# One block of weighted sums, a new order of the steps, and split stores in an audio tower kernel

## The chip, the core and the metric

The kernel runs on one core of one Trainium2 chip. The metric is device time in microseconds, from one launch to its end. Before the change it took 1077.6 us in the median of three runs (1076.0 to 1078.02).

## What is computed

Sixty-four sequences of 256 tokens with 192 features go through three layers; the output has 127 rows of 192 numbers for each sequence.

```python
# 1: windows of four tokens, stride two, pooled by a learned score
A = tanh(x @ W.T + b);  score = A @ V
w = softmax(score[windows]);  h = (w * x[windows]).sum(1) @ P.T + pb       # 127 rows
# 2: attention in a latent space of rank 64, 12 heads of 16 features
z = layernorm(h);  lat = z @ basis.T
s[h] = lat @ head_mats[h] @ lat.T / 8;  v = z @ value_w.T + vb
h = h + softmax(s) @ v
# 3: a feed-forward layer with 8 experts (2 chosen by a grouped router) and a shared one
z = layernorm(h)
h = h + sum_e cw[e] * (silu(z @ w1[e].T) * (z @ w3[e].T)) @ w2[e].T + shared(z)
```

## The kernel before, in words

All five engines have a list of their own, written out by hand, and meet through semaphores. The first two layers are one software pipeline over the 64 batches: `walk` calls `step(it)` on every engine for `it` = 0 to `LAST` - 1 = 78, and a step does a part of many batches at once. `scores(1, it - 9)` in TensorE's step, for instance, is the second third of the heads for batch `it - 9`. The order of calls in a step is the order on that engine; a step's number means something only within one engine, and what ties the engines together is which batch each has reached.

For one batch n the way is as follows. SyncE loads the transposed tokens `xT` (`load_tokens`, two buffers) and the overlapping windows `wins` (`load_frames`, 384 KB, two buffers). TensorE makes the token layer in two halves (`token_layer`, `tok_b`), ScalarE the tanh, VectorE the scores (`score_token`); SyncE shifts these by one row (`shift_scores`), VectorE and ScalarE make the window weights, and GpSimd multiplies and adds the windows (`weigh`, `halve`, `pool_up`). Two transposes and a product give row h (`pooled_transposes`, `pooled_layer`, `pool_b`). After the first norm come `first_transposes`, `latent_layer`, and in thirds of four heads `queries`, `max_scores` (an exact row maximum in fp16 before the real scores) and, once the queries and the maxima have been spread by SyncE into `q_a` and `q_b` (`spread_hi` four transfers, `spread_lo` two, `spread_max` one, `spread_latent` one), `scores` into `s_bank`. ScalarE takes the exponential into `probs` (`exps`, line 618; `probs` lives in the tile `stage`, as does `ctxT`). `weighted(u, n)` (line 1260) makes the weighted sums of a third: four heads, each with 17 columns (16 features and the sum of the weights), each in a 32-column group of the array of its own, in fp32. Each of its matmuls is two records in the trace. After the third third the context is copied by ScalarE (`copy_ctxT`), transposed (`attention_transposes`, line 1271), scaled and added by VectorE; the second norm, its transposes (line 1124) and the gate's logits end the pipeline. `max_transpose` (line 1194) turns the 24 columns of row maxima. Almost all other matmuls go through the helper of line 1113, so that they are told apart by their tiles.

In the first steps, work for the weights is put between: `make_heads`, `split_attn`, `split_heads`, `measure` on VectorE, two all-reduces on GpSimd (lines 379 and 497, the second at `it` = 4), three large loads on SyncE (lines 334 to 338, into the free end of `z2T`), and the splitting of the weights into high and low halves in steps 6 to 11 (`HI_SPLITS` on ScalarE, `LO_SPLITS` on VectorE).

The third layer goes over 16 groups of four batches, 9 experts each, and accumulates into `res`. After the last expert of a group SyncE stores it: `out<-res`, one transfer of 127 partitions by four batches, 381 KB (line 362).

## Time and profile before

| | |
|---|---|
| median of 3 runs | 1077.6 us (1076.0 to 1078.02) |
| the profiled execution itself | 1077.6 us |
| its span | 1075.8 us |
| PE busy | 988.9 us, 92 % |
| DVE busy | 801.8 us, 75 % |
| ACT busy | 695.8 us, 65 % |
| POOL busy | 570.4 us, 53 % |
| mean TensorE clock granted | 0.983 |

The span is what the profiler saw between the first and the last instruction or transfer; the profiled execution's own time is 1.8 us longer, for what lies around it. PE is TensorE, PEld its weight loads, DVE VectorE, ACT ScalarE, POOL GpSimd, and SPq SyncE's queue of issued transfers. Times inside the trace count from the start of the span. A matmul's busy time goes from its start to its modelled end, so successive matmuls overlap; what one costs on the path is the distance to the next one's start.

### The profile page before, as it was taken

To read this page: it belongs to the slowest core of one execution; us is meant where nothing else is said; L and a number is where in the kernel's file an instruction comes from. 1 tells how busy PE (TensorE), PEld (TensorE's weight loads), DVE (VectorE), ACT (ScalarE), POOL (GpSimd) and SP (SyncE) were. 2 spreads that over 40 slices of the span, in tenths; PEclk is the share of its full clock that TensorE was granted. 3 is DMA by queue.
4 is the path that set the end of the run, shared out by engine and by line. 5 is a ranking of instruction groups with operands and counts; after the bars stand their busy time and mean duration, and the time that the engine had idled before them with its cause. 6 is when DMAs were issued, how large, how long until landed. Compare 5 with 4: busy or idle time off the path is not lost.

```text
span 1075.8 us, 27231 instructions
## 1 busy us (share of the span) xinstructions
PE 988.9 (92%) x8608; PEld 685.3 (64%) x8608; DVE 801.8 (75%) x2549; ACT 695.8 (65%) x1722; POOL 570.4 (53%) x964
## 2 busy tenths in 40 slices
PE   2569999999999999999998899999999999999991
PEld 2457677787787777778765445556555565565651
DVE  5457888888888888888887399777677777776772
ACT  0157888889888889989998544444444444544441
POOL 2375666777776676776753434434444344443440
PEclk9999999999999999999999799999999999999996
DMA  7244555555555555555533010000000000000000
GB/s 246 82 112 128 136 152 142 156 146 151 156 146 148 150 146 151 152 149 150 144 90 88 15 21 14 7 21 21 22 20 18 18 18 20 20 20 21 20 18 18
DMA packets 87277, 92.84 MB, mean 86 GB/s; under 512 B 32640, under 2 KB 78304, under 8 KB 86880
## 3 DMA queue, kind: packets, MB, share of 16 engines
q1 hardware_dynamic: 87136, 91.10, 31.7%
q8 instruction: 72, 1.18, 0.5%
q14 instruction: 69, 0.57, 0.2%
HBM read 43.79 MB, written 6.24 MB: 47 GB/s over the span
## 4 chain that ended last, share of the span: by engine, by line
PE 75%; DVE 8%; DMA 4%; SPq 4%; issue 3%; ACT 3%; POOL 0%; ACTq 0%; DVEq 0%; POOLq 0%
PE tok_b L1113 15%; PE s_bank L1113 12%; PE pool_b L1113 9%; PE max_b L1113 8%; PE lat_b_ L1113 7%; PE q_bank L1113 6%; PE ctx_b L1260 5%; PE ctx_b L1113 4%; PE turn_b L1113 4%; DMA q_b<-max_hlT 3%; SPq L307 2%; PE pool_b L1158 2%; DVE res L981 2%; PE turn_b L1271 2%; SPq L315 1%
## 5 line engine op out<-in xcount | busy, mean ns | idle before, releaser
L479 POOL TENSOR_TENSOR q_b<-q_b,q_a 128x254 f16<-128x254 f32 x288 | 186.4, 668 | 259.2 <-ACT q_a L670 258.6
L670 ACT ACTIVATE q_a<-q_b 128x254 f16<-128x254 f32 x288 | 115.7, 415 | 111.0 <-DVE q_b L969 111.0
L898 DVE TENSOR_REDUCE row_max<-max_b 127x4 f32<-127x508 f32 x192 | 130.5, 680 | 58.3 <-PE max_b L1113 57.9
L1113 PE MATMUL tok_b<-w_tok_s,xT 96*128 96x192 f32 (+1 forms) x512 | 123.8, 370 | 29.4 <-DMA xT<-in_x_t 25.8
L618 ACT ACTIVATE stage<-s_bank,exp_scale 127x508 f32<-127x508 f32 x192 | 129.6, 675 | 7.3 <-PE s_bank L1113 6.0
L969 DVE SCALAR_TENSOR_TENSOR q_b<-lat_b_,inner_scale,q_a 128x254 f32<-128x254 f32 x144 | 62.7, 477 | 89.5 <-ACT q_a L659 89.2
L659 ACT ACTIVATE q_a<-tok_b,power 128x508 f32<-128x508 f32 x72 | 49.2, 683 | 107.0 <-PE tok_b L1113 107.0
L1113 PEld LDWEIGHTS tok_b<-w_tok_s,xT 96*128 96x128 f32 (+1 forms) x512 | 89.5, 208 | 43.3 <-issue 23.1
L387 POOL TENSOR_TENSOR wins<-wins,win_e 127x768 f32<-127x768 f32 x64 | 93.8, 1465 | 11.7 <-ACT win_e L533 11.7
L1113 PE MATMUL s_bank<-q_a,lat_a 128*127 128x508 f16 x192 | 78.3, 408 | 11.9 <-DMA q_b<-max_hlT 5.8
L891 DVE TENSOR_TENSOR q_lows<-q_bank,q_pair 128x254 f16<-128x254 f32 x192 | 79.9, 416 | 11.5 <-ACT q_pair L598 8.8
L1260 PE MATMUL ctx_b<-stage,vals 127*17 127x127 f32 x1536 | 80.0, 279 | 0.3 <-ACT stage L618 0.3
L598 ACT ACTIVATE q_pair<-q_bank 128x254 f16<-128x254 f32 x192 | 71.8, 374 | 6.6 <-PE q_bank L1113 4.6
L1113 PE MATMUL max_b<-lat_d,q_pair 128*127 128x254 f16 x384 | 74.5, 275 | 1.2 <-ACT q_pair L598 0.6
L969 DVE SCALAR_TENSOR_TENSOR q_b<-s_bank,inner_scale,q_a 128x254 f32<-128x254 f32 x144 | 62.8, 477 | 17.0 <-PE s_bank L1113 16.7
L1113 PE MATMUL s_bank<-q_b,lat_b 128*127 128x508 f16 x192 | 73.2, 381 | 0.0
L419 POOL TENSOR_TENSOR vpe<-mv,eps 127x2 f32<-127x2 f32 x68 | 13.3, 195 | 112.6 <-DVE mv L954 110.5
L397 POOL TENSOR_TENSOR half<-wins 127x384 f32<-127x384 f32 x64 | 64.9, 1014 | 7.7 <-issue 7.1
L1113 PE MATMUL q_bank<-lat_a,head_hi 128*128 128x127 f16 x384 | 64.4, 221 | 0.0
L1113 PE MATMUL q_bank<-lat_a,head_lo 128*128 128x127 f16 x384 | 64.0, 220 | 0.0
L1113 PEld LDWEIGHTS max_b<-lat_d,q_pair 128*127 128x127 f16 x384 | 51.4, 138 | 16.8 <-ACT q_pair L598 3.2
L1113 PE MATMUL tok_b<-z2T,w_hi 128*128 128x508 f16 x216 | 59.2, 382 | 0.0
(185 smaller groups left out, 3049.1 us busy)
## 6 DMA issues: line engine op xcount, KB each, us to landing
wins<-in_x SPq DMA_DIRECT2D x64, 384.0 KB, 3.5
q_a<-q_pair SPq DMA_DIRECT2D x256, 95.2 KB, 2.2
xT<-in_x_t SPq DMA_DIRECT2D x64, 192.0 KB, 3.0
q_b<-q_lows SPq DMA_DIRECT2D x128, 95.2 KB, 2.2
out<-res SPq DMA_DIRECT2D x16, 381.0 KB
z2T<-in_w SPq DMA_DIRECT2D x2, 1728.0 KB, 8.9
q_pair<-z2T SPq DMA_DIRECT2D x32, 63.5 KB, 2.3
score<-score SPq DMA_DIRECT2D x64, 1.0 KB
```

The costliest lines, as they stand in the source:

```text
L387: pool.tensor_tensor(wins[0:P, n % 2, :, :], wins[0:P, n % 2, :, :], win_e[:, n % 2, :].unsqueeze(2).to_broadcast([P, PL, D]), ALU.mult).t ...
L397: pool.tensor_tensor(half[:], wins[0:P, n % 2, 0:2, :], wins[0:P, n % 2, 2:4, :], ALU.add).then_inc(s["half_done"], 1)
L479: pool.tensor_tensor(inner_lo[:, half_, part], inner[:, half_, part], inner_hi[:, half_, part], ALU.subtract).then_inc(s["inner_lo_done"], 1)
L598: act.activation(q_pair[:, n % 2, u * 2 * P:(u + 1) * 2 * P], q_bank[:, 0:2 * P], ACT.Copy).then_inc(s["q_hi"], 1)
L618: act.activation(probs[:, (n + u) % 2, :], s_bank[0:P, 0:UW], ACT.Exp, scale=exp_scale[0:P, :]).then_inc(s["exp_done"], 1)
L659: act.activation(silu[:, half_, :], banks[half_][:, 0:TB * P], ACT.Silu, scale=power[:, W1:W1 + 1]).then_inc(s["silu_done"], 1)
L670: act.activation(inner_hi[:, half_, part], inner[:, half_, part], ACT.Copy).then_inc(s["inner_hi_done"], 1)
L891: dve.tensor_tensor(q_lows[:, n % 2, cols], q_bank[:, 0:2 * P], q_pair[:, n % 2, cols], ALU.subtract).then_inc(s["q_lo"], 1)
L898: dve.tensor_reduce(row_max[:, n % 2, :].rearrange("p (a q) -> p q a", a=2)[:, 2 * u:2 * u + 2, :], max_bank[0:P, 0:UW].rearrange("p (q a ...
L969: dve.scalar_tensor_tensor(inner[:, half_, part], banks[2 + half_][:, part], inner_scale[:], silu[:, half_, part], ALU.mult, ALU.mult).the ...
L1113: return pe.matmul(out_, lhsT, rhs, start=start, stop=stop)
L1260: last = pe.matmul(ctx_bank[32 * h:32 * h + HV, u * P:(u + 1) * P], vals[:, n % 2, u * U + h, :], probs[:, (n + u) % 2, h * P:(h + 1) * P] ...
```

## The change

1. The three thirds of `weighted` become one call, which waits for all three exponentials and increments `ctx_psum` once a batch. `probs` has four buffers instead of two; `exps`, `copy_ctxT` and `value_copy` wait for the new counts.
2. `max_hl` is 128 columns wide, zeroed once, and `max_transpose` turns all 128 of them.
3. The order of calls and their batch offsets in `step` are new on all engines. On SyncE the rows of the maxima go out directly behind the query transfers, the frames behind them.
4. `LAST` is 78 steps; the opening of the third layer moves by a place.
5. A store goes out as 112 rows and 15 rows. The last group is stored in two halves of two batches, the second of them after its last accumulation.

```diff
-LAST = B + 15
+LAST = B + 14
...
-        max_hl = sb("max_hl", [P, 2, 2 * NH], F16)
+        max_hl = sb("max_hl", [P, 2, 128], F16)
...
-        probs = stage[0:P, 0:2 * UW].rearrange("p (a n) -> p a n", a=2)
+        probs = stage[0:P, 0:4 * UW].rearrange("p (a n) -> p a n", a=4)
...
@@ sync @@
             def step(it):
-                load_tokens(it)
-                spread_hi(it - 8)
-                spread_lo(it - 8)
-                load_frames(it - 1)
-                spread_max(it - 8)
-                spread_latent(it - 7)
-                shift_scores(it - 1)
+                spread_lo(it - 12)
+                spread_max(it - 12)
+                load_frames(it - 6)
+                load_tokens(it - 2)
+                shift_scores(it - 5)
+                spread_latent(it - 11)
+                spread_hi(it - 11)
...
+            def store(first, count):
+
+                for rows in (slice(0, 112), slice(112, P)):
+                    sp.dma_start(out[first:first + count, rows, :].rearrange("b p d -> p b d"),
+                                 res[rows, first:first + count, :]).then_inc(s["stored"], 16)
+
+            for g in range(NG - 1):
 
                 sp.wait_ge(s["acc_done"], E * (g + 1) + NG)
-                sp.dma_start(out[TB * g:TB * g + TB, :, :].rearrange("b p d -> p b d"),
-                             res[:, TB * g:TB * g + TB, :]).then_inc(s["stored"], 16)
+                store(TB * g, TB)
                 copy_last_block(NG + 3 + g)
-            sp.wait_ge(s["stored"], 16 * NG)
+            for half_ in range(2):
+                sp.wait_ge(s["last_acc"], half_ + 1)
+                store(B - TB + 2 * half_, 2)
+            sp.wait_ge(s["stored"], 2 * 16 * (NG + 1))
...
@@ scalar, exps @@
-                    if n >= 1 or u >= 2:
-                        act.wait_ge(s["ctx_psum"], NU * n + u - 1)
-                    act.activation(probs[:, (n + u) % 2, :], s_bank[0:P, 0:UW], ACT.Exp,
+                    if n >= 2 or n == 1 and u:
+                        act.wait_ge(s["ctx_psum"], n if u else n - 1)
+                    act.activation(probs[:, (NU * n + u) % 4, :], s_bank[0:P, 0:UW], ACT.Exp,
...
@@ tensor @@
-                    pe.transpose(lat16[0:2 * NH, 0:P], max_hl[:, n % 2, :], eye16[0:P, 0:P]).then_inc(s["maxT_psum"], 1)
+                    pe.transpose(lat16[:, 0:P], max_hl[:, n % 2, :], eye16[0:P, 0:P]).then_inc(s["maxT_psum"], 1)
...
-            def weighted(u, n):
-
-                if on(n):
-                    pe.wait_ge(s["exp_done"], NU * n + u + 1)
-                    if u == 0:
-                        pe.wait_ge(s["val_done"], n + 1)
-                        if n >= 1:
-                            pe.wait_ge(s["ctxT_copied"], n)
-                    for h in range(U):
-                        last = pe.matmul(ctx_bank[32 * h:32 * h + HV, u * P:(u + 1) * P],
-                                         vals[:, n % 2, u * U + h, :], probs[:, (n + u) % 2, h * P:(h + 1) * P],
-                                         start=True, stop=True, tile_position=(0, 32 * h))
+            def weighted(n):
+
+                if on(n):
+                    pe.wait_ge(s["exp_done"], NU * (n + 1))
+                    pe.wait_ge(s["val_done"], n + 1)
+                    if n >= 1:
+                        pe.wait_ge(s["ctxT_copied"], n)
+                    for u in range(NU):
+                        for h in range(U):
+                            last = pe.matmul(ctx_bank[32 * h:32 * h + HV, u * P:(u + 1) * P], vals[:, n % 2, u * U + h, :],
+                                             probs[:, (NU * n + u) % 4, h * P:(h + 1) * P],
+                                             start=True, stop=True, tile_position=(0, 32 * h))
                     last.then_inc(s["ctx_psum"], 1)
...
             def step(it):
+                max_transpose(it - 9, (s["lat_lo"], it - 8), (s["z1T_copied"], it - 8), (s["maxT_copied"], it - 10))
...
+                pooled_transposes(it - 5, (s["h_copied"], it - 6), (s["pooledT_copied"], it - 6))
+                weighted(it - 10)
+                max_scores(1, it - 8)
...
+                scores(0, it - 9)
...
-                weighted(0, it - 9)
-                scores(2, it - 9)
...
-                weighted(1, it - 9)
-                pooled_transposes(it - 4, (s["h_copied"], it - 5), (s["pooledT_copied"], it - 5))
-                weighted(2, it - 9)
-                token_layer(0, it)
...
-                scores(0, it - 8)
```

How the lists of the engines move shows in three places. The first is TensorE in the middle of the walk. `ctx_b` are the weighted sums, `lat_b_<-eye,max_hl` is the transposition of the maxima, `s_bank` the scores, `q_bank` the queries, `max_b` the maxima products. Before:

```order
L1194 MATMUL lat_b_<-eye,max_hl 24x127
L1260 MATMUL ctx_b<-stage,vals 17x127 x4
L1113 MATMUL s_bank<-q_a,lat_a 127x508
L1113 MATMUL s_bank<-q_b,lat_b 127x508
L1113 MATMUL max_b<-lat_d,q_pair 127x254 x2
L1124 MATMUL turn_b<-eye,z 128x127 x3
...
L1260 MATMUL ctx_b<-stage,vals 17x127 x4
L1158 MATMUL pool_b<-eye_s,pooled 128x127 x2
L1260 MATMUL ctx_b<-stage,vals 17x127 x4
```

and with the change:

```order
L1203 MATMUL lat_b_<-eye,max_hl 128x127
L1122 MATMUL s_bank<-q_a,lat_a 127x508
L1122 MATMUL s_bank<-q_b,lat_b 127x508
L1122 MATMUL turn_b<-gate_hl,z2T 127x16 x3
...
L1133 MATMUL turn_b<-eye,z 128x127 x3
L1167 MATMUL pool_b<-eye_s,pooled 128x127 x2
L1269 MATMUL ctx_b<-stage,vals 17x127 x12
L1122 MATMUL max_b<-lat_d,q_pair 127x254 x2
```

Three groups of four matmuls, each with wide operations on both sides, have become one of twelve; the transposition of the maxima is no longer beside one of them, and is wide.

The second place is SyncE at the start. `z2T<-in_w` are the loads of w1, w3 (1728 KB each) and w2 (864 KB), `xT` the tokens of one batch, `wins` its frames. Before:

```order
L270 DMA stage<-in_core 128x64
L277 DMA xT<-in_x_t 96x2x256
L334 DMA z2T<-in_w 128x3456
L277 DMA xT<-in_x_t 96x2x256
L286 DMA wins<-in_x 128x768
L293 DMA score<-score 127x2
L336 DMA z2T<-in_w 128x3456
L277 DMA xT<-in_x_t 96x2x256
```

and with the change:

```order
L270 DMA stage<-in_core 128x64
L335 DMA z2T<-in_w 128x3456
L337 DMA z2T<-in_w 128x3456
L277 DMA xT<-in_x_t 96x2x256
L339 DMA z2T<-in_w 128x1728
L277 DMA xT<-in_x_t 96x2x256 x3
L293 DMA score<-score 127x2
L286 DMA wins<-in_x 128x768
```

The first tokens stand behind two of the three weight loads, and the first frames behind the tokens of four batches.

The third place is GpSimd at the start. `amax_all<-amax` is an all-reduce; an `ISA` row without tiles beside it belongs to switching between the all-reduce and the ordinary operations. Before:

```order
L379 ISA
L379 ISA amax_all<-amax 128x4
L387 ISA
L387 TENSOR_TENSOR wins<-wins,win_e 127x768
...
L387 TENSOR_TENSOR wins<-wins,win_e 127x768
L497 ISA
L497 ISA amax_all<-amax 128x3
L397 ISA
L397 TENSOR_TENSOR half<-wins 127x384
```

and with the change:

```order
L388 ISA
L388 ISA amax_all<-amax 128x4
L506 ISA amax_all<-amax 128x3
L396 ISA
L396 TENSOR_TENSOR wins<-wins,win_e 127x768
L406 TENSOR_TENSOR half<-wins 127x384
```

The second all-reduce now follows the first, before any frames are weighed, and two of the four switching rows are gone.

## Rows read from the trace of the kernel before

**Rows 1.** The page: its first line

```profile
span 1075.8 us, 27231 instructions
```

**Rows 2.** Two stretches: length, busy PE, PEld, DVE, ACT, POOL, clock, DMA share, GB/s

```profile
115.60:530.80 415.20, 411.45 (x4334) 324.39 (x4329) 344.64 (x1275) 372.06 (x1020) 293.35 (x511) 1.00 0.57 149
...
608.70:1056.30 447.60, 441.63 (x3158) 261.56 (x3156) 336.30 (x907) 213.65 (x433) 189.10 (x300) 1.00 0.07 18
```

**Rows 3.** Timeline of TensorE: token tiles 12 and 63, first score product 63

```profile
115.65 0.43 PE L1113 MATMUL tok_b<-w_tok_s,xT 96*128 96x192 f32 x1
...
530.81 0.43 PE L1113 MATMUL tok_b<-w_tok_s,xT 96*128 96x192 f32 x1
...
590.88 0.40 PE L1113 MATMUL s_bank<-q_a,lat_a 128*127 128x508 f16 x1
```

**Rows 4.** The same, one step in the walk: start, us, operation

```profile
300.73 0.23 PE L1194 MATMUL lat_b_<-eye,max_hl 127*24 127x127 f16 x1
...
301.10 0.43 PE L1113 MATMUL s_bank<-q_a,lat_a 128*127 128x508 f16 x1
301.37 0.38 PE L1113 MATMUL s_bank<-q_b,lat_b 128*127 128x508 f16 x1
...
302.14 0.22 PE L1113 MATMUL q_bank<-lat_a,head_lo 128*128 128x127 f16 x1
...
303.00 0.41 PE L1260 MATMUL ctx_b<-stage,vals 127*17 127x127 f32 x8
303.34 0.92 PE L1113 MATMUL tok_b<-w_tok_s,xT 96*128 96x192 f32 x4
...
305.10 0.38 PE L1113 MATMUL s_bank<-q_a,lat_a 128*127 128x508 f16 x1
305.31 0.38 PE L1113 MATMUL s_bank<-q_b,lat_b 128*127 128x508 f16 x1
...
308.74 0.23 PE L1194 MATMUL lat_b_<-eye,max_hl 127*24 127x127 f16 x1
```

**Rows 5.** The same, the second group of weighted sums in short windows

```profile
302.29 0.30 PE L1260 MATMUL ctx_b<-stage,vals 127*17 127x127 f32 x4
...
302.41 0.29 PE L1260 MATMUL ctx_b<-stage,vals 127*17 127x127 f32 x4
302.63 0.43 PE L1158 MATMUL pool_b<-eye_s,pooled 127*128 127x127 f32 x2
```

**Rows 6.** Waits from 115.6 to 530.8: engine, total us, times, longest

```profile
ACT z1T L569 <- PE lat_b_ L1124: 22.7, 51, 0.4
ACT stage L627 <- PE ctx_b L1260: 15.2, 51, 0.6
...
PE s_bank L1113 <- DMA q_b<-max_hlT: 2.9, 6, 0.7
...
SPq L307 <- ACT q_pair L598: 35.3, 44, 1.5
```

**Rows 7.** Timeline of SyncE's issues: a frame transfer

```profile
309.39 0.60 SPq L286 DMA_DIRECT2D wins<-in_x  x1
```

**Rows 8.** The start: a stretch, and timeline rows of TensorE and GpSimd

```profile
8.00:16.00 8.00, 2.90 (x8) 2.42 (x8) 5.13 (x9) 0.47 (x1) 0.00 (x0) 1.00 1.02 336
...
11.60 2.90 PE L1113 MATMUL tok_b<-w_tok_s,xT 96*128 96x192 f32 x8 [11.60 <-DMA xT<-in_x_t]
...
52.77 0.98 POOL L397 TENSOR_TENSOR half<-wins 127x384 f32<-127x384 f32 x1 [7.13 <-issue]
...
58.97 0.69 PE L1113 MATMUL tok_b<-w_tok_s,xT 96*128 96x192 f32 x1 [3.79 <-DMA xT<-in_x_t]
```

**Rows 9.** The end: last issue, the stretch behind it, a transfer's time to land

```profile
1056.33 0.23 SPq L362 DMA_DIRECT2D out<-res  x1
...
1057.20:1075.00 17.80, 0.00 (x0) 0.00 (x0) 0.00 (x0) 0.00 (x0) 0.00 (x0) 0.50 0.07 22
...
q_pair<-z2T SPq DMA_DIRECT2D x32, 63.5 KB, 2.3
```

More of the change, by code:

```diff
@@ L483, in step @@
                 second_lo(it - 13)
-                second_shift(it - 7)
-                halve(it - 3)
-                variance(it - 6)
-                power_of(it - 6)
-                first_shift(it - 6)
-                pool_up(it - 3)
-                first_hi(it - 6)
-                first_lo(it - 6)
-                weigh(it - 2)
+                variance(it - 8)
+                power_of(it - 8)
+                first_shift(it - 8)
+                first_hi(it - 8)
+                first_lo(it - 8)
+                weigh(it - 5)
+                second_shift(it - 8)
+                halve(it - 5)
+                pool_up(it - 5)
                 if is_number(it, FFN_MAX):
@@ L512, in _ @@
                     pool.wait_ge(s["ranks_started"], started)
-            for n in range(2, NE * NG):
+            for n in range(1, NE * NG):
                 inner_los(n, n % 2)
@@ L1091, in gate_part @@
                     then(dve.tensor_tensor(choice[:], masked, norm.to_broadcast([P, B, E]), ALU.mult))
+            accumulate(0, 0, E, 0)
             gate_part(0)
@@ L1355, in step @@
             def step(it):
+                max_transpose(it - 9, (s["lat_lo"], it - 8), (s["z1T_copied"], it - 8), (s["maxT_copied"], it - 10))
+                scores(2, it - 10)
+                gate_layer(it - 14, (s["res_done"], it - 11), (s["z2T_copied"], it - 14), (s["logits_copied"], it - 15))
+                token_layer(1, it - 1)
+                max_scores(0, it - 8, vals_before=it - 9)
+                queries(1, it - 8)
+                second_transposes(it - 13, (s["logits_copied"], it - 14), (s["res_done"], it - 11), (s["z2T_copied"], it - 14))
```

120 lines of the change are left out of this document (54 added, 66 removed).

## The prediction

> **What bounds the kernel now.** I began with the page and the stretches. The span of 1075.8 us [rows 1] falls into five parts [rows 2, 3]: the start, until token tile 12 at 115.65; the steady walk over the batches, 51 steps to token tile 63 at 530.81; the walk running empty, until the last score product starts at 590.88 and the last transposed rows are copied at about 608.7; the feed-forward part; and a last stretch with no engine busy at all. In the walk TensorE is busy 411.45 of 415.20 us at full clock. A step lasts 415.2 / 51 = 8.14 us on average, and an undisturbed one 8.01 (300.73 to 308.74 for the transposed maxima [rows 4]); so 0.13 a step is disturbance, of which TensorE's own waits for `max_hlT` are a part [rows 6]. Of the other engines I read only what they wait [rows 6]: ScalarE (22.7 + 15.2) / 51 = 0.74 us a step, so its work fills 7.40; and SyncE, which issues eleven transfers a step, 35.3 / 51 = 0.69, so 7.45. VectorE and GpSimd wait longer. TensorE is the bound, and the next two stand 0.7 us behind it.
>
> Then the order of starts inside one step [rows 4], since a busy TensorE is not yet a working one. A narrow matmul of 17 columns costs more than its stream wherever it meets wide ones. The 508 columns of a score product take 0.21 (305.10 to 305.31), so the 127 of a query matmul take 0.05 to 0.06, but from the last of these to the first weighted sum it is 0.15 (302.14 to 302.29): 0.09 extra at the way in. Inside a group, the second four start 0.12 after the first four [rows 5], while from these second four to the next wide operation it is 0.22 (302.41 to 302.63): 0.10 extra at the way out. The first score product behind a group then holds the next one for 0.27 (301.10 to 301.37), against 0.21 elsewhere: another 0.05. This is paid three times a step, and the 24-column transposition of the maxima shares the first of the three ways in.
>
> **The change, part by part.**
>
> *Weighted sums in one piece.* The same twelve matmuls (24 records) now follow each other, behind one pair of transposes and ahead of a maxima product, and the transposition of the maxima is 128 columns wide. Before: first group with the transposition, 0.37 from 300.73 to 301.10 and the way in, 0.46; second and third, 302.14 to 303.34, less 0.06 for the query and 0.27 for the two transposes (0.37 from 302.63 to 303.00, less a way in), 0.87; slow successors twice, 0.11. Sum 1.44. After: 0.09 in, 5 x 0.12 + 0.22 for six fours, 0.05 for one successor, 0.06 for the transposition as an ordinary one: 1.02. So 0.42 a step, and 8.01 becomes 7.59. What no row shows is the seam between two groups without anything between them. Its bounds are 0.12, as inside a group, and 0.34 for a whole group, what one costs alone (303.00 to 303.34), which would give 0.09 + 3 x 0.34 + 0.11 = 1.22, so only 0.22 less, and 7.79. I take 0.12: the inner seam, too, puts new weights into the same columns, so it is the nearest row.
>
> The Trainium skill ("TensorE: Matmul & The Clock Gate", Part 3, What overlaps and what doesn't) says that a weight load overlaps matmuls in flight only where its row group differs. All of these use the same 127 rows, so by that rule each seam would expose a load, and the sum would go towards the upper bound; the inner seam of 0.12 hides nearly all of it.
>
> *The schedule dealt anew.* I put the measured lengths one behind the other in the new order, with 7.59 a step. ScalarE needs 7.40 of it, SyncE 7.45, so their slack falls from 0.7 to 0.19 and 0.14, but no wait of TensorE follows by itself: exponentials end some 0.9 ahead of the weighted sums that now want all three, the context copy some 0.5 ahead of its transposes, the query copies 0.4 or more ahead of the maxima products. The fourth buffer for the exponentials is what lets the third one run ahead. The 0.13 of disturbance I keep: less slack to catch up in, but the maxima rows no longer queue behind 384 KB of frames, which is the wait that TensorE shows. Steady part: 51 x 0.42 = **21.4 us less**.
>
> *The start.* SyncE now issues both 1728 KB weight copies ahead of token tile 0 (order, second place). At about 336 GB/s [rows 8] 3.5 MB take 10.5 us; the first tile started at 11.60 and should start at 20 to 22. That isn't lost whole. GpSimd stands for 7.13 us behind its second all-reduce, and works on frames again at 52.77; token tile 6 waits for this until 58.97 [rows 8]. Now the two all-reduces are adjacent, with nothing to switch between them (order, third place): the second one waits for VectorE's last weight maximum, which by my placing ends at some 43, and 0.4 and 7.1 later, about 51, the frames of batch 0 can be weighed. Frames 2, scores and their shift follow, and token tile 6 comes near 59 again. From there to tile 12 the steps took 9.4 us each; all attention work now stands one step further back, so less of it falls into these, which also carry the splitting of weights. I take **4 us less**, with bounds of 10 less (one such step wholly saved) and 10 more (the whole delay of the first tile kept).
>
> *Running empty.* Score product 63 comes one step later, but further on in the order: it starts 1.8 us behind its step's first token matmul now (303.34 to 305.10 [rows 4]) and will start 1.3 ahead of it (0.43 + 0.39 + 0.22 + 0.29 for a score product, the context transposes, a maxima product and the latent layer between them). At the 7.29 us that these steps take, (60.1 - 1.8) / 8, that is 9 x 7.29 - 1.3 = 64.3 instead of 60.1, 4.2 more. From there to the last transposed rows there is one step fewer of the short kind (about 2 us each). **2.2 us more**, bounds -4 and +6. The feed-forward part, 447.6 us, has the same matmuls and products; its first accumulation and one row of the opening move by a place, which I cost at nothing because either order hands VectorE the same list before the router's ranks.
>
> *The stores.* The last engine work ends at 1056.3, and the last store, issued at 1056.33, is written until the end: 19.5 us [rows 9], at 22 GB/s and 0.07 of the sixteen DMA engines, which is one of them. 127 rows are evidently not dealt out, while 128 or 64 rows are. Now the last two batches alone remain, in 112 rows and 15. Two issues at 0.64 (with the gap, as the wide ones of [rows 7]) and 2.3 to land, as a 64-row copy [rows 9]: 3.6. If the 15 rows went to one engine, their 30 packets at 17.8 / (4 x 127) = 0.035 would add 1.1. **16 us less**, bounds 13 and 17. The other stores are covered by matmuls; if they weren't, nothing would wait for them either before the end.
>
> The Trainium skill ("DMA: Bandwidth & Descriptors", Why a DMA increments its semaphore by 16 and not by 1) gives the engines as the largest number up to 16 that divides the outer dimension: 1 for 127, 16 for 112, 15 for 15. By it the 1.1 us above do not arise; the one engine for 127 rows agrees with the 0.07.
>
> **Sum.** -21.4 - 4 + 2.2 - 16 = -39.2. The profiled execution took 1077.6 us itself, which is also the median of the runs: **1038.4 us**.
>
> **The rivals.**
>
> *Seams.* Each group inside the block costs 0.34 after all: 7.79 a step, 0.22 x 51 = 11.2 less instead of 21.4, **1049 us**. For it: four-column-group work has never been seen longer than eight records. Against: the inner seam. A start at its late bound, 14 us worse than taken, lands near the same time. 0.20.
>
> *No shorter step.* The gaps around the groups are waits for exponentials and not a matter of narrow against wide, or the tighter loops through ScalarE give back what TensorE gains. Then only start, end and stores remain: **1060 us**. For it: the busy view can't tell a gap of 0.1 from work, and each group does wait for an exponential. Against: the way out costs as much, and there is nothing to wait for there. 0.12. The Trainium skill ("TensorEngine Tiling (Array Packing)", Key Properties) says that a change of tiling mode drains the engine; the 0.15 against 0.06 agrees, and this is why the rival gets no more.
>
> *A second wait in SyncE's list: slower.* The rows of the maxima now stand directly behind the query transfers, so SyncE arrives there sooner, within some 0.2 us of ScalarE's copy by my placing. If the copy is late by 0.6 (about the length of one exponential), that wait comes on top of the 0.69 for the query copies, since everything behind it moves too: 7.45 + 0.69 + 0.6 = 8.74, 0.6 above today, 51 x 0.6 = 30.6 more, **1090 us**. It decides from 8.5 a step on, where 0.39 x 51 = 20 us have eaten what start, end and stores gain. Against: SyncE's first wait would shrink as the second grows. 0.05.
>
> **The numbers.** The forecast has 0.62, and alone would reach from 1030 to 1045. Seams 0.20, no shorter step 0.12, slower 0.05, and 0.01 for a sum that comes out at nothing. About 0.2 % is what a measurement of this kernel can tell from no change (2.2 us). Range 1027 to 1057: at the low end the early bound of the start, a seam of 0.10 and less disturbance; at the high end the seams and half of the next rival. Faster 0.94, same 0.01, slower 0.05.
>
> **What would show it.** Weighted sums as one block of 24 records, 0.75 to 0.85 long; steps of 7.5 to 7.6, with TensorE busy over 98 % of the walk; SyncE's and ScalarE's waits down by 0.4 a step. First token matmul at 20 to 22, the sixth tile near 59. No store wait over 5 us at the end. Wrong would be: a step above 7.8, a new top row of TensorE waiting for ScalarE's exponentials or for `max_hlT`, or token tile 12 later than 120.

## The result, and the profile after

The changed kernel takes **1070.8 us** in the median of nine runs, beside 1076.0 for the kernel before on the same chip: a ratio of 0.9943, with a 95 % interval of 0.9924 to 0.9962. It is faster by 0.6 % where I had forecast 3.6 %. One of the nine runs, 1626.7 us at a mean granted clock of 0.618, was in a slow state and is not in the ratio. The profiled execution took 1069.1 us, and its span is 8.5 us shorter than that of [rows 1]. Tables below show the spans of profiled executions, where parts can be added up.

The page's first line, and the walk and the feed-forward part as stretches of the kernel after (columns as in [rows 2]):

```profile
span 1067.3 us, 27245 instructions
...
108.22:536.09 427.87, 390.27 (x4336) 337.72 (x4333) 346.69 (x1275) 376.98 (x1022) 298.78 (x513) 1.00 0.55 145
614.77:1063.40 448.63, 442.91 (x3155) 261.52 (x3153) 335.78 (x905) 213.61 (x433) 189.81 (x300) 0.99 0.07 18
```

The timeline of TensorE after, the rows that answer to [rows 3] and [rows 8] (token tiles 0, 6, 12, 63, and score product 63):

```profile
21.36 0.98 PE L1122 MATMUL tok_b<-w_tok_s,xT 96*128 96x192 f32 x2 [21.36 <-DMA xT<-in_x_t]
...
60.45 0.56 PE L1122 MATMUL tok_b<-w_tok_s,xT 96*128 96x192 f32 x2 [1.16 <-DVE score L829]
...
108.22 0.54 PE L1122 MATMUL tok_b<-w_tok_s,xT 96*128 96x192 f32 x2
...
536.09 0.71 PE L1122 MATMUL tok_b<-w_tok_s,xT 96*128 96x192 f32 x3
...
600.40 0.43 PE L1122 MATMUL s_bank<-q_a,lat_a 128*127 128x508 f16 x1 [1.27 <-DMA q_b<-max_hlT]
```

| part | before | after | difference | forecast |
|---|---|---|---|---|
| start, to token tile 12 | 115.65 | 108.22 | -7.4 | -4 |
| walk, 51 steps | 415.16 | 427.87 | **+12.7** | **-21.4** |
| running empty, to score product 63 and to the last `z2T` | 77.9 | 78.7 | +0.8 | +2.2 |
| feed-forward, to the issue of the last store (after: of the first of its four pieces) | 447.7 | 448.7 | +1.0 | 0 |
| behind that issue | 19.5 | 3.8 | -15.6 | -16 |

One row is off, by 34 us. TensorE was busy all but 3.8 us of the walk before; after, it is idle for 37.6 of it. The waits of the kernel after from 108.22 to 536.09 name what it is idle for. (The first row is ScalarE, which waits for TensorE in its turn; a wait of PE and one of its weight loads, PEld, can be the same time, so the rows don't add up.)

```profile
ACT stage L625 <- PE s_bank L1122: 38.0, 33, 2.3
...
PE s_bank L1122 <- DMA q_b<-q_lows: 23.2, 14, 2.3
PEld s_bank L1122 <- DMA q_b<-max_hlT: 22.0, 22, 1.7
...
PE s_bank L1122 <- DMA q_b<-max_hlT: 14.3, 17, 1.4
```

TensorE's rows all name transfers that SyncE issues, and a transfer of the low queries lands 2.2 us after its issue in either kernel (median from 200 to 500), so the question is when they were issued. Here is SyncE's timeline for one step before (start, us for the issue itself):

```profile
309.39 0.60 SPq L286 DMA_DIRECT2D wins<-in_x  x1
310.04 0.69 SPq L322 DMA_DIRECT2D q_b<-max_hlT  x1
310.77 0.49 SPq L299 DMA_DIRECT2D lat_b<-lat_a  x1
311.31 0.63 SPq L293 DMA_DIRECT2D score<-score  x1
311.98 0.79 SPq L277 DMA_DIRECT2D xT<-in_x_t  x1
313.48 2.40 SPq L307 DMA_DIRECT2D q_a<-q_pair  x4
315.93 1.28 SPq L315 DMA_DIRECT2D q_b<-q_lows  x2
```

and after:

```profile
322.26 0.40 SPq L286 DMA_DIRECT2D wins<-in_x  x1
322.71 0.42 SPq L277 DMA_DIRECT2D xT<-in_x_t  x1
323.18 0.65 SPq L293 DMA_DIRECT2D score<-score  x1
323.87 1.66 SPq L299 DMA_DIRECT2D lat_b<-lat_a  x1
325.57 2.52 SPq L307 DMA_DIRECT2D q_a<-q_pair  x4
328.14 1.24 SPq L315 DMA_DIRECT2D q_b<-q_lows  x2
329.43 0.69 SPq L322 DMA_DIRECT2D q_b<-max_hlT  x1
330.17 0.40 SPq L286 DMA_DIRECT2D wins<-in_x  x1
```

Two things matter here. Before, there is a hole of 0.71 us between 312.77 and 313.48: SyncE waits for the query copy (35.3 us in all, [rows 6]). After, the rows stand wall to wall, and even this quiet step, without a wait, lasts 330.17 - 322.26 = 7.91 us, more than the 7.59 that I gave TensorE. And the same transfer, the latent rows, takes 1.66 us to issue instead of 0.49, while frames and tokens take 0.40 and 0.42 instead of 0.60 and 0.79. The same eleven transfers in another order make a longer list: over the whole walk the issues add up to 7.85 us a step instead of 6.97, without the short gaps between them, and SyncE still waits 18.0 us in all, 0.35 a step, where it waited 36.6. My first question was what an issue's length depends on.

The last two views show two other terms. TensorE's timeline after: two transposes, the block of weighted sums, and what follows:

```profile
312.86 0.39 PE L1167 MATMUL pool_b<-eye_s,pooled 127*128 127x127 f32 x2
313.17 0.85 PE L1269 MATMUL ctx_b<-stage,vals 127*17 127x127 f32 x24
313.95 0.32 PE L1122 MATMUL max_b<-lat_d,q_pair 128*127 128x254 f16 x1
```

The block costs 313.95 - 313.17 = 0.78 us, where 5 x 0.12 + 0.22 = 0.82 was forecast. The end, where 19.5 us stood [rows 9]:

```profile
1063.46 1.76 SPq L363 DMA_DIRECT2D out<-res  x4
...
1064.20:1067.00 2.80, 0.00 (x0) 0.00 (x0) 0.00 (x0) 0.00 (x0) 0.00 (x0) 0.83 0.52 139
```

Four issues stand there, not two: both halves of the last group go out back to back, the last piece at 1064.76.

### The profile page after: what moved, and what is told of

It reads as the page before. It is cut to its first block, busy times and chain, and to the rows that moved or that the text cites. A ratio compares the mean times of both kernels' runs of the same rounds, so it can differ in the third digit from the quotient of the medians.

```text
span 1067.3 us, 27245 instructions
## 1 busy us (share of the span) xinstructions
PE 957.6 (90%) x8608; PEld 694.4 (65%) x8608; DVE 803.8 (75%) x2549; ACT 701.2 (66%) x1722; POOL 578.4 (54%) x965
## 4 chain that ended last, share of the span: by engine, by line
PE 51%; SPq 14%; DVE 12%; issue 9%; DMA 8%; ACT 3%; POOL 2%; DVEq 0%; POOLq 0%; ACTq 0%
PE tok_b L1122 10%; PE s_bank L1122 9%; PE pool_b L1122 7%; PE lat_b_ L1122 6%; SPq L307 5%; PE max_b L1122 5%; DMA q_b<-q_lows 4%; PE q_bank L1122 4%; PE ctx_b L1122 4%; DMA q_b<-max_hlT 3%; SPq L315 3%; PE turn_b L1122 3%; SPq L299 3%; DVE res L988 2%; PE ctx_b L1269 1%
## 5 line engine op out<-in xcount | busy, mean ns | idle before, releaser
L677 ACT ACTIVATE q_a<-q_b 128x254 f16<-128x254 f32 x288 | 115.6, 415 | 110.9 <-DVE q_b L976 110.9
L1122 PE MATMUL tok_b<-w_tok_s,xT 96*128 96x192 f32 (+1 forms) x512 | 121.1, 364 | 34.4 <-DMA xT<-in_x_t 21.4
L1122 PE MATMUL s_bank<-q_a,lat_a 128*127 128x508 f16 x192 | 75.1, 391 | 40.7 <-DMA q_b<-q_lows 23.6
L477 POOL TENSOR_TENSOR z<-xn,z 127x192 f16<-127x192 f32 x64 | 35.3, 551 | 88.7 <-ACT xn L642 88.7
L1122 PE MATMUL max_b<-lat_d,q_pair 128*127 128x254 f16 x384 | 76.7, 281 | 3.4 <-ACT q_pair L605 3.0
L976 DVE SCALAR_TENSOR_TENSOR q_b<-s_bank,inner_scale,q_a 128x254 f32<-128x254 f32 x144 | 62.7, 477 | 17.4 <-PE s_bank L1122 16.7
L829 DVE CUSTOM_DVE_ANT_0 dot<-tok_b,v_tok_s,vb_s 128x192 f32<-128x192 f32 x128 | 52.5, 413 | 11.5 <-ACT tok_b L531 11.5
L1122 PE MATMUL lat_b_<-z2T,w_hi 128*128 128x508 f16 x216 | 59.0, 381 | 0.0
```

The source lines that it names most:

```text
L677: act.activation(inner_hi[:, half_, part], inner[:, half_, part], ACT.Copy).then_inc(s["inner_hi_done"], 1)
L829: ins = dve.tensor_tensor_reduce(out=dot[:, c, :], in0=tok_bank[:, c * D:(c + 1) * D], in1=v_tok_s[:], scale=1.0, scalar=vb_s[:, 0:1], op0 ...
L976: dve.scalar_tensor_tensor(inner[:, half_, part], banks[2 + half_][:, part], inner_scale[:], silu[:, half_, part], ALU.mult, ALU.mult).the ...
L1122: return pe.matmul(out_, lhsT, rhs, start=start, stop=stop)
```

## Experiments

Each time is compared with the kernel before on the same chip; its median there was 1076.3 (e1 to e4), 1072.0 (e5, e6, e10, e11), 1075.5 (e7, e9, e12, e13) and 1072.1 us (e8, e14 to e16), so kernels of different groups are compared by their ratios. The last three columns come from one profiled execution each, in us; "tile 12" is the start of token tile 12. "e5 e2" is e5, an edit on top of e2, and so on.

| kernel | median us | ratio (95 %) | span | tile 12 | walk, mean step |
|---|---|---|---|---|---|
| changed kernel | 1070.8 | 0.9943 (0.9924 to 0.9962) | 1067.3 | 108.2 | 8.39 |
| e1 order: shift, tokens, queries | 1044.8 | 0.9723 (0.9673 to 0.9774) | 1043.8 | 110.5 | 7.93 |
| e2 shift behind latent rows | 1041.6 | 0.9691 (0.9652 to 0.9730) | 1040.6 | 110.4 | 7.85 |
| e3 shift in 112 + 15 rows | 1065.2 | 0.9916 (0.9887 to 0.9945) | 1065.4 | 111.7 | 8.27 |
| e4 undivided stores | 1091.4 | 1.0143 (1.0097 to 1.0190) | 1084.0 | 110.7 | 8.34 |
| e16 frames behind latent rows | 1034.5 | 0.9662 (0.9634 to 0.9689) | 1034.9 | 112.3 | 7.66 |
| e13 shift issued by GpSimd | 1028.3 | 0.9568 (0.9543 to 0.9593) | 1026.6 | 110.6 | 7.56 |
| e9 before, neighbours of after | 1089.5 | 1.0125 (1.0089 to 1.0162) | 1088.3 | 111.1 | 8.44 |
| e8 before, maxima first | 1068.5 | 0.9968 (0.9951 to 0.9986) | 1069.0 | 115.3 | 8.05 |
| e7 before, divided stores | 1059.2 | 0.9852 (0.9824 to 0.9879) | 1058.8 | 114.4 | 8.16 |
| e14 before, shift by GpSimd | 1087.4 | 1.0155 (1.0124 to 1.0185) | 1084.4 | 119.3 | 8.25 |
| e5 e2, weight loads two steps later | 1029.7 | 0.9604 (0.9584 to 0.9625) | 1029.7 | 104.9 | 7.75 |
| e6 e2, narrow maxima | 1039.6 | 0.9693 (0.9670 to 0.9717) | 1039.7 | 111.6 | 7.80 |
| e10 e2, shift by GpSimd | 1038.1 | 0.9685 (0.9664 to 0.9706) | 1035.9 | 111.2 | 7.74 |
| e11 e10, weight loads two steps later | 1029.7 | 0.9601 (0.9583 to 0.9618) | 1026.6 | 102.7 | 7.74 |
| **e12** e11, shift in a gap | **1020.2** | **0.9484 (0.9455 to 0.9514)** | 1017.5 | 101.4 | 7.57 |
| e15 e12, narrow maxima | 1024.4 | 0.9558 (0.9527 to 0.9590) | 1023.2 | 100.4 | 7.70 |

### What an issue costs: the order of the list

Two theories: the backlog (frames and tokens next to each other fill the queues, and whatever comes next is held), and the single engine (only what follows the score shift, whose 127 rows go to one DMA engine, is held).

```diff
 spread_lo(it - 12); spread_max(it - 12); load_frames(it - 6)
-load_tokens(it - 2); shift_scores(it - 5); spread_latent(it - 11); spread_hi(it - 11)
+spread_latent(it - 11); shift_scores(it - 5); load_tokens(it - 2); spread_hi(it - 11)   # e1
+load_tokens(it - 2); spread_latent(it - 11); shift_scores(it - 5); spread_hi(it - 11)   # e2
```

> The changed kernel with SyncE's calls in another order within the step: queries low, maxima, frames, latent, shift, tokens, queries high. Backlog theory (an issue is held back while two large transfers, 384 and 192 KB, stand unfinished directly ahead of it): the latent copy is issued in 0.5 to 0.6 us instead of 1.62, the tokens in 0.8, SyncE's list sums to 7.4 us a step or less, and TensorE is the bound again: walk steps of 7.5 to 7.65 us on average instead of 8.39, 38 to 45 us less for the kernel, 1025 to 1033. Single-engine theory (what is held is whatever follows the 127-row shift of the scores): the tokens now take 1.5 or more behind it, the list stays over 8.2, total 1060 to 1070. Third theory (the tight loops between the engines, not SyncE, hold the step at 8.4): the issue times shrink but the step stays, 1065 to 1072.

> The changed kernel with the latent copy directly behind frames and tokens, and the shift of the scores between it and the high queries. Backlog theory: the latent copy is still held, 1.4 us or more, perhaps 2.0 since it comes 0.66 us sooner; the time stays within 8 us of the changed kernel. Single-engine theory: the latent copy takes 0.5, and the first high query transfer behind the shift takes over 1.5 instead; the time stays, too. The issue times in the trace decide, not the total.

Neither theory had the totals: 1044.8 lies between the two ranges of e1, and e2, where both said that the time would stay, is 27 us shorter. The issue times decide. In e1 the latent rows fell to 0.49 and the tokens, now behind the shift, rose from 0.42 to 1.08 in the median. In e2 the latent rows stand directly behind frames and tokens, the heaviest neighbourhood there is, and take 0.49: the backlog alone holds nothing. In the issue durations (min/median/max, ns) of the kernel after, in the walk,

```profile
L299 SPq DMA_DIRECT2D lat_b<-lat_a x52: 974/1607/2350, 107.1 to 534.5; - x52
```

and of e2:

```profile
L299 SPq DMA_DIRECT2D lat_b<-lat_a x51: 485/490/1407, 115.2 to 508.2; - x51
```

What follows the shift in e2 is often the wait for the query copy (10.8 us in the stretch from 200 to 500), and the hold passes in it: in the 16 of 38 steps in which SyncE stands for 0.45 us or more behind the shift, the first query transfer takes 0.53 in the median; in the 20 in which it doesn't wait, 1.04, which is below the 1.5 that I expected. So what is held is what follows the shift, and the order of calls alone takes 24 and 27 us from the span.

```diff
-sp.dma_start(score[0:P, n % 2, 2:4], score[1:128, n % 2, 0:2])...
+for a, b in ((0, 112), (112, P)):                                   # e3, on the changed kernel
+    sp.dma_start(score[a:b, n % 2, 2:4], score[a + 1:b + 1, n % 2, 0:2])...
```

> The changed kernel with the shift of the scores in 112 and 15 rows, so two transfers on many engines in place of one on a single engine. Single-engine theory: the latent copy behind it is issued in 0.5 us, a gain of 1.1 less the 0.6 of the added issue, and the step falls by 0.4 or more: 1050 or less. Backlog theory: the latent copy is still held by the frames and tokens until they are through, only later by 0.6 us in the list, so that it takes about 1.0; list and step change by under 0.2 us, total within 10 us of the changed kernel's 1070.

The latent rows are back at 0.55, with nothing moved. But the two issues of the shift now cost 0.55 and 0.87 in the median instead of one of 0.65; why the second is the longer one is open. The list is only 0.15 shorter (7.70 a step), and the span loses 1.9 us: the 1050 or less that the single-engine theory expected was missed. The Trainium skill ("DMA: Bandwidth & Descriptors", Why a DMA increments its semaphore by 16 and not by 1) deals 127 rows to 1 engine, 112 to 16 and 15 to 15; that dividing the copy takes the hold off the latent rows agrees. Few rows alone don't hold anything: in the kernel before, the maxima rows go into two rows of `q_b` directly behind 384 KB of frames (310.04 above), and the latent rows behind them take 0.49.

Then three kernels that set what stands ahead of the shift. e16 moves the frames of the changed kernel behind the latent rows; e9 gives the kernel before the neighbours of the changed one; e8 moves only the maxima rows ahead of the frames there, as the change does.

```diff
-load_frames(it - 6); load_tokens(it - 2); shift_scores(it - 5); spread_latent(it - 11); spread_hi(it - 11)
+load_tokens(it - 2); shift_scores(it - 5); spread_latent(it - 11); load_frames(it - 6); spread_hi(it - 11)   # e16
...
-load_tokens(it); spread_hi; spread_lo; load_frames; spread_max; spread_latent; shift_scores
+spread_hi; spread_lo; spread_max; load_frames; load_tokens(it + 1); shift_scores; spread_latent   # e9
+load_tokens(it); spread_hi; spread_lo; spread_max; load_frames; spread_latent; shift_scores       # e8
```

> The changed kernel with only the frames moved in SyncE's list, behind the latent rows: low queries, maxima, tokens, score shift, latent rows, frames, high queries. The neighbours of the shift stay, but 384 KB no longer stand ahead of it. If the hold behind the shift grows with what its one DMA engine has yet to write: the latent rows' issue falls from 1.6 to 0.5 to 0.9 us, the list from 8.3 to 7.5 to 7.9, total 1035 to 1055. If the hold belongs to the shift and its follower alone: 1.4 us or more, total above 1065.

> The kernel before, with only SyncE's list changed so that its neighbours are those of the changed kernel: high and low queries, maxima, frames, tokens of the next batch, score shift, latent rows. If what is issued behind the score shift is held longer the more stands ahead of the shift: latent rows' issue about 1.6 us, tokens back at 0.42, windows at 0.40, list from 7.35 to 7.7 to 8.0, SyncE's wait for the query copies down to 0.1 to 0.4, TensorE still mostly covered, 0 to 10 us more. If the long issue belongs to the new schedule and not to the neighbours: latent rows' issue below 0.7 us and the total within 2 us of before or better.

> The kernel before, with only the maxima rows ahead of the frames in SyncE's list. If the 384 KB of frames ahead of the maxima rows are what TensorE waits for there (9.6 us in all, a part of the 0.13 a step): 2 to 6 us less. If long issues on SyncE are the cause and not the frames' bytes: within 2 us.

The issue behind the shift: the latent rows in e16, then in e9; the tokens in the kernel before, then in e8:

```profile
L299 SPq DMA_DIRECT2D lat_b<-lat_a x51: 678/1057/1255, 117.4 to 500.9; - x51
```
```profile
L299 SPq DMA_DIRECT2D lat_b<-lat_a x52: 967/1586/2407, 112.4 to 541.8; - x52
```
```profile
L277 SPq DMA_DIRECT2D xT<-in_x_t x51: 773/789/1170, 115.7 to 523.7; - x51
```
```profile
L277 SPq DMA_DIRECT2D xT<-in_x_t x51: 774/1027/1574, 115.3 to 519.1; - x51
```

Over the 0.49 and 0.42 that these two take where nothing holds them, the hold is 0.37 us in the kernel before (frames, then two small transfers, then the shift), 0.61 in e8 and 0.66 in e1 (frames, one small one), 0.57 in e16 (tokens directly ahead), and 1.12 and 1.10 in the changed kernel and e9 (frames and tokens directly ahead). For the tokens these are upper figures: 0.42 is what they take behind the frames, but in e14 (below), behind the latent rows and with no shift ahead, they take 0.59, for a reason that is open. In either reading the hold grows with the bytes issued just ahead of the shift. That its one engine has these yet to move would explain it; no row here shows what one engine has in its queue.

e9 shows that the hold does not need the new schedule: 14 us *lost* in the kernel before by the order of SyncE's calls alone, more than the 10 at the edge of what I expected. VectorE then waits for the shift, 15.9 us from 200 to 500 where it was 0.5, and TensorE for VectorE:

```profile
DVE win_top L834 <- DMA score<-score: 15.9, 22, 1.5
...
PEld max_b L1115 <- DVE row_max L900: 10.7, 17, 1.3
```

e8 gains the 2 to 6 us that were expected of it. e16 takes 32 us from the span by moving one call and lands at 1034.5, inside the range of the prediction. The Trainium skill ("Perfetto Trace Analysis", DMA Instruction — HWDGE) says that an issue lasts until all descriptors are generated, and that there may be more of them than the descriptor buffer holds. No run here shows that buffer; a dependence on what stands ahead would fit it.

### The shift taken off the list: issued by GpSimd

```diff
 def step(it):   # sync
-    shift_scores(it - 5)
...
 def step(it):   # gpsimd
     first_shift(it - 8)
+    shift_scores(it - 3)                                            # e13, on the changed kernel
```

> The changed kernel with one edit: the score shift leaves SyncE's list for GpSimd's, in that same gap. Everything else of the change stays, the order of SyncE's other transfers too. If SyncE's list is the whole of what the forecast missed: the latent rows' issue falls from 1.6 to 0.5 us, TensorE's waits for DMA vanish, steps of 7.5 to 7.7, token tile 63 some 39 to 45 us earlier, and the total at the forecast's 1027 to 1038. If the issue times stay long for another reason (fetches, frames and tokens ahead): a list of 7.6 or more, total above 1045.

Here is the walk of e13 as a stretch, the only row of its waits in which TensorE waits for a transfer, and two of SyncE's own waits:

```profile
110.62:496.06 385.44, 385.42 (x4336) 332.99 (x4333) 342.40 (x1275) 373.59 (x1022) 326.48 (x562) 1.00 0.61 161
...
PEld s_bank L1122 <- DMA q_b<-max_hlT: 0.2, 1, 0.2
...
SPq L301 <- ACT q_pair L605: 55.2, 49, 1.6
SPq L316 <- ACT max_hlT L614: 7.9, 27, 0.5
```

TensorE is busy 385.42 of 385.44 us; SyncE has (55.2 + 7.9) / 51 = 1.24 us of slack a step again. With this one edit the walk is 29.7 us shorter than before, and the whole change is worth 4.3 %. So in the walk nothing else of the schedule holds TensorE up. The edit takes two things off SyncE, though: the hold and the shift's own 0.65. e16, in which the shift stays and only the order differs, has a walk of 390.9 us, 24.3 shorter than before.

The same idea on the kernel before, and on e2:

```diff
 weigh(it - 2)
+shift_scores(it - 1)        # e14, GpSimd's step of the kernel before
...
 pool_up(it - 5)
+shift_scores(it - 2)        # e10, GpSimd's step of e2
```

> The kernel before with one edit: GpSimd issues the score shift, at the end of its step, where it waits 1.3 us for VectorE anyway. If before was bound by TensorE's own list (8.01 a step) with the 0.13 of disturbance coming through SyncE: steps of 8.01 to 8.05 in the mean, 3 to 6 us less. If SyncE's list (7.45 of 8.14) already bounded it in part: a median step below 7.95 and over 8 us less. If GpSimd's issue disturbs VectorE or lands too late for the window maximum: slower than before.

> The kernel with the score shift behind the latent rows, in which GpSimd issues the score shift, at the end of its own step. If SyncE's list is the bound: it loses one transfer of 0.7 to 0.9 us, the wait for the query copies comes back (0.3 us a step or more), steps fall from a mean of 7.85 to 7.55 to 7.7, 8 to 15 us less in all: 1027 to 1034. If TensorE's own list or ScalarE's bounds the steps of 7.56 already: median step unchanged, mean 7.75 to 7.85, total 1037 to 1042. If GpSimd's issue or the later landing of the shifted scores makes a wait of its own (VectorE or GpSimd late with the window weights): a longer step, total above 1043.

e14 took the third way, and is a loss: issued from there, the shift often lands after VectorE wants it. The waits of e14 from 120 to 530, where VectorE waited 1.3 us for the shift in the kernel before:

```profile
DVE win_top L832 <- DMA score<-score: 10.5, 22, 0.8
...
PEld max_b L1113 <- DVE row_max L898: 4.4, 11, 0.6
...
PE max_b L1113 <- DVE row_max L898: 3.2, 9, 0.5
```

TensorE's wait ahead of this product (`max_b`) is longer by 0.10 us a step than in the kernel before, which accounts for the 5.5 us of its walk; the 3.7 of its start I did not trace. e10 rid SyncE of its load and TensorE of every wait for it, yet its ratio is e2's: 0.9685 and 0.9691. Its steps are all alike, 7.73, with a new 0.28 us ahead of the transposition of the maxima. Its timeline:

```profile
306.11 0.62 POOL L388 DMA_DIRECT2D score<-score  x1
...
306.72 0.63 DVE L922 SCALAR_TENSOR_TENSOR max_hl<-row_max,max_hl 127x12 f16<-127x12 f32 x1
...
306.75 0.56 POOL L476 TENSOR_TENSOR z<-xn,z 127x192 f16<-127x192 f32 x1
...
307.47 0.10 PEld L1203 LDWEIGHTS lat_b_<-eye,max_hl 127*128 127x128 f16 x1 [0.29 <-issue]
```

The issue takes GpSimd 0.62 us and pushes its subtraction (`z`) back by 0.16, so that it covers the whole of VectorE's second maxima instruction, which takes 0.15 where the two do not meet and ends only behind the other engine where they do. I moved the issue to the place where GpSimd waits for ScalarE anyway:

```diff
 first_shift(it - 8)
+shift_scores(it - 3)        # e12, on e11
...
 pool_up(it - 5)
-shift_scores(it - 2)
```

> Late weight loads and the score shift issued by GpSimd, but one place further on in its step: behind the first shift, where GpSimd waits 0.65 us for ScalarE anyway, not behind the pooled sum. In the kernel with both, GpSimd's issue (0.62 us) overlaps VectorE's second maxima instruction, which then lasts 0.64 instead of 0.37, and the transposition of the maxima waits 0.28 us for it each step. If this overlap is the cause of the 7.73 us step: that instruction is back at 0.37, the wait is gone, steps of 7.45 to 7.55, 9 to 14 us less than the 1029.7 of that kernel: 1016 to 1021. If 7.73 is the length of TensorE's own list or of another loop: step within 0.05 of 7.73, total 1028 to 1031.

In e12's groups from 200 to 500 that instruction is back at a mean of 0.39, and the step at 7.54 in the median:

```profile
L922 DVE SCALAR_TENSOR_TENSOR max_hl<-row_max,max_hl 127x12 f16<-127x12 f32 x40 | 15.7, 392 | 0.0
```

The ratio goes from 0.9601 to 0.9484, the span from 1026.6 to 1017.5. The expectation named the issue as what overlaps; the timeline says that it is the subtraction behind it. Nor is the instruction free of it in e12: in 30 of the 40 steps it still takes 0.45, since the subtraction starts 0.12 ahead of it and it ends 0.03 behind; in 7 steps they do not meet, and it takes 0.15. The Trainium skill ("SBUF — State Buffer", SBUF: two separate sides) describes one pair of ports that VectorE and GpSimd share by an exclusive lock for a whole instruction; the 0.15 against 0.45 and 0.63 us agrees.

### The other terms alone

```diff
-pe.transpose(lat16[:, 0:P], max_hl[:, n % 2, :], eye16...)
+pe.transpose(lat16[0:2 * NH, 0:P], max_hl[:, n % 2, 0:2 * NH], eye16...)   # e6 on e2, e15 on e12
```

> The kernel with the score shift behind the latent rows, in which the transposition of the maxima takes 24 columns again instead of 128. If a change between narrow and wide costs as I took it (0.09 in, 0.05 for what follows): the start behind the transposition comes 0.1 to 0.15 later in each step; where TensorE is the bound, 5 to 8 us more in all (1047 to 1050). If SyncE's list is still the bound of this kernel's steps: 0 to 2 us more (1041.6 to 1044).

> The fastest version so far (late weights, score shift issued by GpSimd in its gap, 1020.2 us), with the transposition of the maxima 24 columns wide again. With the padding TensorE is the bound there at 7.54 a step. If a narrow matmul between wide ones costs 0.09 at the way in and 0.05 behind, as I took it: steps of 7.63 to 7.70, 5 to 8 us more, 1025 to 1028. If it is free: within 2 us.

e6 has e2's ratio to 0.0002, though its median step is 0.09 longer (7.67 against 7.58): where SyncE is the bound, the padding gains nothing in all. In e15 TensorE is the bound, and the timeline has

```profile
303.71 0.22 PE L1122 MATMUL q_bank<-lat_a,head_lo 128*128 128x127 f16 x1
303.86 0.23 PE L1203 MATMUL lat_b_<-eye,max_hl 127*24 127x127 f16 x1
304.02 0.43 PE L1122 MATMUL s_bank<-q_a,lat_a 128*127 128x508 f16 x1
```

against this of e12:

```profile
307.71 0.22 PE L1122 MATMUL q_bank<-lat_a,head_lo 128*128 128x127 f16 x1
307.87 0.22 PE L1203 MATMUL lat_b_<-eye,max_hl 127*128 127x127 f16 x1
307.93 0.38 PE L1122 MATMUL s_bank<-q_a,lat_a 128*127 128x508 f16 x1
```

From the transposition to the score product it is 0.16 instead of 0.06, and the score product then holds its follower 0.05 longer: the step is 0.14 longer, as the prediction's terms have it. The total is 4.2 us more by the medians, 8 by the ratios, 5.7 by the spans.

```diff
-for rows in (slice(0, 112), slice(112, P)): ...
+one transfer of 127 rows for four batches     # e4, on the changed kernel; e7: the kernel before, split in 112 + 15 rows, last group undivided by batches
```

> The changed kernel with the old stores: one transfer of 127 rows by four batches for each group, the last one after the last accumulation. Store theory: the end is 15 to 16 us longer (19.5 us behind the last issue instead of 3.9), everything else within 1 us: 1085 to 1087, so slower than the kernel before. If the stores also disturb what runs beside them in the last 450 us, more than 17 longer.

> The kernel before, with its stores in 112 and 15 rows and nothing else; the last group still goes out as four batches. If one DMA engine for 127 rows is what the end of the span waits for: the last landing falls from 19.5 to 3.5 to 5 us, 14 to 16 us less than before: 1057 to 1060. If the split costs something elsewhere (thirty-two issues instead of sixteen): less than 12 gained.

e7 is 16.3 us faster than the kernel before, and its span ends 3.5 us behind the first of its two last issues: the split by rows is all of the gain, and in the kernel before it costs nothing elsewhere. e4 is less clear. Its profiled execution has a span 16.7 us longer than that of the changed kernel, as expected, but its three other runs took 5.5 to 6 us more, its median of 1091.4 lies above the 1085 to 1087 expected, and by the ratios the undivided stores cost 21.5 us. What these runs lost beyond the end stays open.

```diff
-if is_number(it, W1_MAX - 1):
+if is_number(it, W1_MAX - 1 + 2):      # and so for w3 and w2; e5 on e2, e11 on e10
```

> The kernel with the score shift behind the latent rows, in which the three weight loads are issued two SyncE steps later, so that token tiles 0 to 2 stand ahead of them. If the start is bound by the order of these loads: token tile 0 starts near 12 us instead of 22.5, token tile 6 3 to 8 us earlier, total 3 to 8 us below that kernel's 1041.6, so 1034 to 1039. If the start hangs on the last weight maximum and the second all-reduce of GpSimd alone: token tile 0 near 12, but token tile 6 within 1.5 us of 61.3 or later, since the weights now land later, and the total at 1041 to 1046.

> The score shift issued by GpSimd and the weight loads two steps later, together. If both effects are real and stand in different parts of the span, they add: 11 to 23 us below 1041.6, 1019 to 1031. If only one of them is, the time is that of its own kernel within 2 us.

Token tile 0 is back at 11.6, tile 6 at 53.6 instead of 61.3, tile 12 at 104.9 instead of 110.4. The ratio of e5 is 0.0087 below e2's, 9 us, somewhat over the 3 to 8 expected. Of the 10.9 us between the spans the start has 5.5, and the walk, which the edit does not touch, has 5.1 (a mean step of 7.75 against 7.85), which I did not trace. So of the 11 us by which the first tile is late, some 5.5 were lost and not the whole, as the prediction said. e11 is no better than e5 (0.9601 and 0.9604) though its start is: its steps are the 7.73 of e10.

## Why the prediction was wrong

**The step that failed** is the one in "The schedule dealt anew": "SyncE 7.45, so their slack falls from 0.7 to 0.19 and 0.14, but no wait of TensorE follows by itself". I had read SyncE's load from its waits [rows 6] and carried it over as a property of the eleven transfers. It belongs to their order. In the changed kernel the list alone takes 7.91 in a quiet step, and its slack is gone. The steady part came out at +12.7 instead of -21.4. This is the miss: with only the frames moved in the list (e16) the steady part is -24.3, and with the shift off the list (e13) -29.7.

**The 0.13 of disturbance** I kept, although I had named its cause rightly and the change takes it away: e8, in which only the maxima rows move ahead of the frames, has a mean step 0.04 above the median one in the kernel before. In the new schedule it hangs on SyncE's slack. With slack there (e13, e12) the mean step is within 0.03 of the median one; without it a long issue goes on to TensorE. So the steady term was sized too small as well, by 8.3 us: 0.10 a step of disturbance that need not stay, and 7.535 instead of 7.59 for the undisturbed step.

**The rivals.** *Seams* is refuted: the block takes 0.78, not 1.1. *No shorter step* gave 1060, came nearest, and its reason was wrong: with TensorE busy 385.42 of 385.44 us (e13) the shorter step is there, and a narrow operation between wide ones costs 0.14 with nothing to wait for (e15). *A second wait in SyncE's list* looked at the right engine for the wrong thing: SyncE waits 1.7 us for `max_hlT` in the whole walk; its list grew by an issue, not by a wait. That a saturated SyncE would decide, it had right. Its 0.39 a step, for what start, end and stores gain, should be 17.8 / 51 = 0.35; nothing hangs on it.

**The weighted sums** (-0.42 a step) held: e13's undisturbed step is 0.48 shorter than 8.01. Which part of the new order has the other 0.06 was not separated.

**Start.** Tile 0 at 21.36 (20 to 22 forecast), tile 6 at 60.45 (59), GpSimd's frames of batch 0 at 49.4 (51), tile 12 at -7.4 instead of -4, within the bounds. In e1 to e4, whose start is the same, tile 12 stands at 110.4 to 111.7, so 2 to 3 us of the -7.4 belong to this one execution. **Running empty.** Score product 63 at 64.3 behind token tile 63, as worked out (64.2 to 64.9 in e2 to e4, 63.2 in e1); the rest 3.4 shorter instead of 2. **Feed-forward.** 1.0 more instead of nothing, not looked into. **Stores.** -15.6 for -16, partly by luck: I counted two issues of 0.64 and 2.3 to land; four issues remained, 0.43 apart, and the span ended 2.5 behind the start of the last.

**My range** ended at 1057: I held all cases in which SyncE matters at 0.05, since its slack was as large as ScalarE's. The timeline of before has 0.49 for the latent rows and 0.79 for the tokens, which stand behind the score shift there; to ask why could have shown that these lengths are no constants.

## What to carry to other kernels

An engine that only issues transfers has a load like any other, and the length of an issue depends on what stands ahead of it: before an order is changed, read from the timeline which issues are long and behind which neighbour they stand, and put a real wait, not more issues, behind a copy of 127 rows, as e2 does. When a tighter schedule gains nothing, look at the waits for the first engine whose rows stand wall to wall, and take one piece of work away from it (e13) before doubting the rest. A piece that is moved to another engine needs a place where that engine waits anyway: 0.6 us in the wrong place of GpSimd's step cost 9 us of span (e11, e12).

## What the hardware showed unexpectedly

- A transfer that SyncE issues directly behind one of 127 rows takes 0.2 to 1.1 us longer to issue, the more bytes were issued just ahead of that one (tokens at most 0.37 in the kernel before, 0.61 in e8 and 0.66 in e1; latent rows 0.57 in e16, 1.12 in the changed kernel). Behind the same copy divided into 112 and 15 rows (e3) the latent rows take 0.06 longer.
- Beyond that, 33 issues between 110 and 530 us of the changed kernel last over 0.35 us more than the median of their kind; 29 of them start within two microseconds of a packet of instruction code on queue q8, where a random moment does in 35 of 100 cases (15 of 19 in the kernel before, by chance 36 of 100). The page's row of that queue:

```profile
q8 instruction: 72, 1.18, 0.5%
```

This is a coincidence in time; no run took the code packets away, so that they hold an issue is not shown.
- A VectorE instruction of 0.15 us lasts 0.63 when a GpSimd one starts with it (e10), and 0.45 when that one starts 0.12 earlier (e12): in both cases to just behind its end.
